# Second adder layer in per-image halves: split first units and a new order of the small products

## The diff under test

The first 12 units of DVE and the first 7 of ACT in layer two are each split into two of 256 elements, one for each image. The halves of image 0 begin as soon as image 0 is in `t2p`: 6 on DVE ahead of the edges of image 1 and 6 behind them, 4 on ACT ahead of the ReLU of image 1 and 3 behind it. The halves of image 1 and the 53 whole units come after. PE does the three products of `shift_second(0)` together, ahead of layer one's image 1; it does `shift_second(1)` after the first 8 sums of halves, and both passes of `second_sums` behind all the halves. Further, `halves_third`, `mixer` and the products for `mix` move from ahead of layer two to behind it, the product of `half_w3` to just ahead of layer three's sums, and `wvo` to behind layer three (its copies to behind the softmax of block three). Two of the 512-wide matmuls on zeros (`keep_warm`) go: one ahead of layer two, one behind it.

```diff
@@ -45,7 +45,7 @@
 NORM2_CUTS, LATE_CUTS, SHIFT_CUT = (4, 7), (6, 8), 5
-AHEAD, SHIFT_AHEAD = 4, 2
+AHEAD, HALVES, HALVES_FIRST, GATHER_FIRST = 4, (12, 7), (6, 4), 8
 SECOND = (0, 2, 3, 1)
@@ -327,14 +327,17 @@
-        units = [(1, b, os) for b in range(B) for os in range(OS)] + [(2, t, os) for t in range(TAPS) for os in range(OS)] \
-            + [(3, 0, P1 * j + k) for k in range(P1) for j in range(GR)]
         VECTOR, SCALAR = range(2)
...
             return SCALAR if (u in ACT_OUT if layer == 3 else u in ACT_OS) else VECTOR
+        layer2 = [(t, os) for t in range(TAPS) for os in range(OS)]
+        halved = [unit for e in (VECTOR, SCALAR) for unit in [v for v in layer2 if engine(2, v[1]) == e][:HALVES[e]]]
+        units = [(1, b, os, b) for b in range(B) for os in range(OS)] + [(2, t, os, b) for b in range(B) for t, os in layer2 if (t, os) in halved] \
+            + [(2, t, os, None) for t, os in layer2 if (t, os) not in halved] + [(3, 0, P1 * j + k, None) for k in range(P1) for j in range(GR)]
@@ -344,7 +347,11 @@
         def layer_units(layer, e, b=None):
-            return [(tap, u, i) for l, tap, u, on, i in numbered if l == layer and on == e and (b is None or tap == b)]
+            return [(tap, u, i) for l, tap, u, at, on, i in numbered if l == layer and on == e and at == b]
+        def window(tap, b=None):
+            return t2p[:, slice(0, B) if b is None else b, tap // KX:tap // KX + H, tap % KX:tap % KX + W]
@@ -360,7 +367,7 @@
             for e, used in ((VECTOR, used_dve), (SCALAR, used_act)):
-                eng.wait_ge(used, 1 + max(i for l, tap, _, on, i in numbered if on == e and l == layer and (l > 1 or tap == b)))
+                eng.wait_ge(used, 1 + max(i for l, _, _, at, on, i in numbered if on == e and l == layer and (l > 1 or at == b)))
@@ -622,7 +629,8 @@
                 slot = slot.rearrange("p (b y x) -> p b y x", b=B, y=H) if len(src.shape) == 4 else slot
-                slot = slot.rearrange("p (b n) -> p b n", b=B) if len(src.shape) == 3 else slot
+                slot = slot.rearrange("p (b n) -> p b n", b=B) if len(src.shape) == 3 and src.shape[1] == B else slot
+                slot = rows(slot[:, 0:PX]) if len(src.shape) == 3 and src.shape[1] == H else slot
                 act.activation(slot[:, 0:PX] if len(src.shape) == 2 else slot, src, ACT.Abs, bias=bias, scale=0.5).then_inc(unit_act, 1)
@@ -650,19 +658,25 @@
             act.copy(inside(t2p, 0), rows(bank(0, 2)[:, 0:PX])).then_inc(t2_act, 1)
+            def second_units(b, some):
+                for tap, os, i in layer_units(2, SCALAR, b)[some]:
+                    distance(window(tap, b), n2a[:, tap * OS + os:tap * OS + os + 1], i)
+            act.wait_ge(halves_dve, 2)
+            act.wait_ge(t2_act, 1)
+            second_units(0, slice(0, HALVES_FIRST[SCALAR]))
             first_relu(1)
-            act.wait_ge(wvo_pe, 1)
-            act.copy(wvo[:, :], PB[:, 7, 0:C]).then_inc(wvo_act, 1)
-            act.activation(o_bias, PB[:, 7, C:C + 1], ACT.Identity, bias=col("bo")).then_inc(wvo_act, 1)
-            act.wait_ge(t2_act, 1)
+            second_units(0, slice(HALVES_FIRST[SCALAR], None))
             act.wait_ge(t2_dve, 1)
-            for tap, os, i in layer_units(2, SCALAR):
-                distance(t2p[:, :, tap // KX:tap // KX + H, tap % KX:tap % KX + W], n2a[:, tap * OS + os:tap * OS + os + 1], i)
+            second_units(1, slice(None))
+            second_units(None, slice(None))
             for b in range(B):
...
             act.copy(t3[:, 0:PX], PB[:, 0, 0:PX]).then_inc(t3_act, 1)
+            act.wait_ge(halves_dve, 3)
             act.wait_ge(t3_dve, 1)
@@ -685,6 +699,9 @@
                 act.activation(attn[:, b], fine(b), ACT.Exp, bias=low[:, b:b + 1], scale=-1.0, accum_out=esum[:, b:b + 1]).then_inc(exp2_act, 1)
+            act.wait_ge(wvo_pe, 1)
+            act.copy(wvo[:, :], PB[:, 6, 0:C]).then_inc(wvo_act, 1)
+            act.activation(o_bias, PB[:, 6, C:C + 1], ACT.Identity, bias=col("bo")).then_inc(wvo_act, 1)
             act.wait_ge(own_pe, 1)
@@ -922,6 +939,7 @@
                 slot = slot.rearrange("p (b y x) -> p b y x", b=B, y=H) if len(src.shape) == 4 else slot
+                slot = rows(slot[:, 0:PX]) if len(src.shape) == 3 else slot
                 dve.tensor_scalar(slot[:, 0:PX] if len(src.shape) == 2 and src.shape[-1] == PX else slot, src, w, None, ALU.max).then_inc(unit_dve, 1)
@@ -955,18 +973,25 @@
             dve.tensor_copy(parts[:, 1], bank(1, 3)[:, 0:PX]).then_inc(parts_dve, 1)
+            def second_units(b, some):
+                for tap, os, i in layer_units(2, VECTOR, b)[some]:
+                    distance(window(tap, b), w2a[:, tap * OS + os:tap * OS + os + 1], i)
+            dve.wait_ge(t2_act, 1)
+            second_units(0, slice(0, HALVES_FIRST[VECTOR]))
             edges(1)
-            mixer()
-            halves_third()
+            second_units(0, slice(HALVES_FIRST[VECTOR], None))
             dve.wait_ge(c2_pe, 2)
             dve.tensor_copy(inside(t2p, 1), rows(bank(1, 2)[:, 0:PX])).then_inc(t2_dve, 1)
-            dve.wait_ge(t2_act, 1)
             dve.wait_ge(t2_dve, 1)
-            for tap, os, i in layer_units(2, VECTOR):
-                distance(t2p[:, :, tap // KX:tap // KX + H, tap % KX:tap % KX + W], w2a[:, tap * OS + os:tap * OS + os + 1], i)
+            second_units(1, slice(None))
+            second_units(None, slice(None))
             summed(dve, 2)
...
                 dve.tensor_copy(parts[:, b], PB[:, 4, PX * b:PX * b + PX]).then_inc(parts_dve, 1)
+            halves_third()
+            mixer()
             dve.wait_ge(c3_pe, 2)
@@ -1268,8 +1293,8 @@
-                chosen = [v for v in numbered if v[0] == layer and (b is None or v[1] == b)]
-                for k, (l, tap, u, on, i) in list(enumerate(chosen))[lo:hi]:
+                chosen = [v for v in numbered if v[0] == layer and v[3] == b]
+                for k, (l, tap, u, at, on, i) in list(enumerate(chosen))[lo:hi]:
                     pe.wait_ge(unit_act if on else unit_dve, i + 1)
@@ -1277,7 +1302,7 @@
                     elif l == 2:
-                        ins = add(4, k % GR, sel8[:, u], slot)
+                        ins = add(4, k % GR, sel8[:, u], slot) if at is None else add(4, k % GR, sel8[:, u], slot[:, 0:PX], PX, PX * at)
                     else:
@@ -1349,42 +1374,43 @@
             shift_first(1)
-            shift_second(0, range(0, SHIFT_AHEAD))
+            shift_second(0, range(KX))
             first_layer(1)
-            shift_second(0, range(SHIFT_AHEAD, KX))
             for g in range(GR - 1):
...
             fold_first(1)
+            gather(2, 0, 0, GATHER_FIRST)
+            shift_second(1, range(KX))
+            gather(2, 0, GATHER_FIRST)
+            gather(2, 1)
+            pe.wait_ge(t2_act, 1)
+            second_sums(0, range(TAPS))
+            pe.wait_ge(t2_dve, 1)
+            second_sums(1, range(TAPS))
+            gather(2)
             mm(PB[0:C2, 3, 0:C4], bn(bn_scale, 4, 0, C4).to_broadcast([C4, C2]), ident[0:C4, 0:C4], start=True, stop=True, tile_position=(0, 0))
...
                skip_group_check=True).then_inc(fold_pe, 1)
-            pe.wait_ge(t2_act, 1)
-            second_sums(0, range(TAPS))
-            pe.wait_ge(late_in, 16)
-            mm(PB[:, 7, 0:C], l3[:, 2 * C:3 * C], l3[:, 3 * C:4 * C], start=True, stop=True)
-            mm(PB[:, 7, C:C + 1], l3[:, 3 * C:4 * C], col("bv"), start=True, stop=True).then_inc(wvo_pe, 1)
-            shift_second(1, range(KX))
+            keep_warm(2, 1)
+            for b in range(B):
+                pe.wait_ge(parts_dve, 1 + b + 1)
+                mm(PB[0:P1, 5 + b, 0:PX], fold[:, 0:P1], parts[:, b], start=True, stop=True).then_inc(fold2_pe, 1)
+            keep_warm(2, 2)
+            for b in range(B):
+                pe.wait_ge(a2_act, b + 1)
+                mm(PB[:, b, 0:PX], shift3, a2[:, b], start=True, stop=True).then_inc(c3_pe, 1)
             pe.wait_ge(halves_dve, 3)
...
             mm(PB[:, 3], half_w3[:, :], ones, start=True, stop=False, skip_group_check=True)
-            keep_warm(0, 1)
-            pe.wait_ge(t2_dve, 1)
-            second_sums(1, range(TAPS))
-            gather(2)
-            keep_warm(2, 2)
-            for b in range(B):
-                pe.wait_ge(parts_dve, 1 + b + 1)
-                mm(PB[0:P1, 5 + b, 0:PX], fold[:, 0:P1], parts[:, b], start=True, stop=True).then_inc(fold2_pe, 1)
-            keep_warm(2, 2)
-            for b in range(B):
-                pe.wait_ge(a2_act, b + 1)
-                mm(PB[:, b, 0:PX], shift3, a2[:, b], start=True, stop=True).then_inc(c3_pe, 1)
             mm(PB[:, 3], half_t3[:, :], a2[:].rearrange("p b n -> p (b n)"), start=False, stop=False, skip_group_check=True)
             gather(3)
+            pe.wait_ge(late_in, 16)
+            mm(PB[:, 6, 0:C], l3[:, 2 * C:3 * C], l3[:, 3 * C:4 * C], start=True, stop=True)
```

(10 more changed lines are left out.)

## What the kernel has to compute

```python
def adder_conv(x, w, stride=1, pad=0):
    Cout, Cin, k, _ = w.shape
    p = _patches(x, k, stride, pad)
    B, CKK, Ho, Wo = p.shape
    pf = p.reshape(B, CKK, Ho * Wo).transpose(0, 2, 1)
    wf = w.reshape(Cout, CKK)
    out = jax.lax.map(lambda wr: -jnp.sum(jnp.abs(pf - wr), axis=-1), wf)
    return out.transpose(1, 0, 2).reshape(B, Cout, Ho, Wo)
...
out = adder_conv(shift_conv(x, w1s), w1a)
out = jax.nn.relu(bn(out, g1, b1, m1, v1))
out = adder_conv(shift_conv(out, w2s, stride=1, pad=1), w2a, pad=1)
out = jax.nn.relu(bn(out, g2, b2, m2, v2))
out = adder_conv(shift_conv(out, w3s), w3a)
out = bn(out, g3, b3, m3, v3)
return jax.nn.relu(out + x)
```

## The kernel as it stood

| | |
|---|---|
| time, median of 3 (lowest to highest) | 162.28 us (161.95 to 162.46) |
| profiled execution: its own time, span of the slowest core | 162.21 us, 160.4 us |
| spans of the 8 cores | 159.7 to 160.4 us |
| granted TensorE clock by core | 0.989 to 1.000 |
| PE busy | 151.9 us (95% of the span), 1317 matmuls |
| DVE busy | 124.7 us (78%) |
| ACT busy | 97.5 us (61%) |
| chain that ended last | PE 81%, DVE 13%, ACT 2% |

### One profiled run, no edit

The page is one execution under the profiler, slowest core; times in us unless marked ns, Lnnn a source line. Parts: engine busy times, 40 slices in busy tenths (PEclk is TensorE's granted clock), DMA queues, the critical chain, the costliest instruction groups (busy, mean ns, idle before and its releaser), DMA issues.

```text
span 160.4 us, 3342 instructions; the slowest of 8 cores (159.7 to 160.4 us)
## 1 busy us (share of the span) xinstructions
PE 151.9 (95%) x1317; PEld 96.4 (60%) x1317; DVE 124.7 (78%) x314; ACT 97.5 (61%) x218; POOL 24.7 (15%) x50
## 2 busy tenths in 40 slices
PE   6988999899999999999999999999999996999993
PEld 2676665466897887654655443455555453768772
DVE  1796688999689999664699993799999996243782
ACT  3887559733252353452499992799999994440280
POOL 6296060940000031000000000000000004510000
PEclk9999999999999999999999999999999999999999
DMA  3712894000000000000000000000000000000001
GB/s 101 234 59 66 208 270 166 2 4 0 4 0 4 0 0 0 0 0 4 0 2 4 0 0 0 0 4 2 0 0 4 0 0 2 4 2 0 0 0 65
DMA packets 2357, 4.86 MB, mean 30 GB/s; under 512 B 483, under 2 KB 1317, under 8 KB 2341
## 3 DMA queue, kind: packets, MB, share of 16 engines
q1 hardware_dynamic: 2063, 4.37, 9.4%
q10 hardware_dynamic: 278, 0.27, 0.5%
HBM read 4.32 MB, written 0.32 MB: 29 GB/s over the span
## 4 chain that ended last, share of the span: by engine, by line
PE 81%; DVE 13%; ACT 2%; issue 2%; POOL 0%; POOLq 0%
PE PB L1277 19%; PE PB L1267 15%; PE PB L1243 9%; PE PB L1045 4%; PE PB L1404 4%; DVE x L728 3%; DVE prob L843 2%; PE PB L1255 2%; PE PB L1309 2%; PE PB L1107 2%; PE PB L1445 2%; PE PB L1069 1%; PE PB L1237 1%; ACT prob L534 1%; PE PB L1453 1%
## 5 line engine op out<-in xcount | busy, mean ns | idle before, releaser
L925 DVE TENSOR_SCALAR prob<-t,adder_pack 128x512 f32<-128x512 f32 (+1 forms) x86 | 33.0, 470 | 0.1
L1277 PE MATMUL PB<-products,adder_pack 128*32 128x512 f32 x104 | 30.5, 603 | 0.4 <-ACT products L626 0.4
L1277 PE MATMUL PB<-prob,adder_pack 128*32 128x512 f32 x152 | 30.6, 597 | 0.0
L626 ACT ACTIVATE products<-PB,n3a 128x512 f32<-128x512 f32 x52 | 30.2, 885 | 0.5 <-DVE t L971 0.5
L1267 PE MATMUL PB<-prob,adder_pack 128*32 128x512 f32 (+1 forms) x110 | 20.8, 561 | 0.0
L1267 PE MATMUL PB<-products,adder_pack 128*32 128x512 f32 (+1 forms) x66 | 19.5, 555 | 0.0
L925 DVE TENSOR_SCALAR prob<-t2p,adder_pack 128x512 f32<-128x512 f32 x45 | 17.9, 488 | 0.1
L626 ACT ACTIVATE products<-t2p,n2a 128x512 f32<-128x512 f32 x27 | 16.8, 722 | 1.5 <-issue 1.5
L1243 PE MATMUL PB<-x2p,ffw 128*128 128x256 f32 x72 | 17.4, 382 | 0.0
L1277 PEld LDWEIGHTS PB<-prob,adder_pack 128*32 128x32 f32 x152 | 13.1, 108 | 5.8 <-DVE prob L925 1.8
L1243 PEld LDWEIGHTS PB<-x2p,ffw 128*128 128x128 f32 x72 | 13.1, 189 | 1.7
(11 more groups left out here) (279 smaller groups left out, 265.6 us busy)
## 6 DMA issues: line engine op xcount, KB each, us to landing
ffw<-in_dw SPq DMA_DIRECT2D x2, 576.0 KB, 6.8
late_pack<-in_late SPq DMA_DIRECT2D x1, 864.0 KB, 9.8
adder_pack<-in_adder SPq DMA_DIRECT2D x1, 407.5 KB, 8.2
attn_pack<-in_attn SPq DMA_DIRECT2D x1, 386.0 KB, 6.0
ffn_pack<-in_ffn SPq DMA_DIRECT2D x1, 320.0 KB, 3.0
depth_pack<-in_depth SPq DMA_DIRECT2D x1, 274.0 KB, 7.1
x_raw<-in_x SPq DMA_DIRECT2D x2, 128.0 KB, 2.8
pos_rows<-postab SPq DMA_DIRECT2D x1, 256.0 KB, 3.4
```

What stands on the lines that cost most here:

```text
L626: act.activation(slot[:, 0:PX] if len(src.shape) == 2 else slot, src, ACT.Abs, bias=bias, scale=0.5).then_inc(unit_act, 1)
L925: dve.tensor_scalar(slot[:, 0:PX] if len(src.shape) == 2 and src.shape[-1] == PX else slot, src, w, None, ALU.max).then_inc(unit_dve, 1)
L1277: ins = mm(PB[P1 * j:P1 * j + P1, 3], sel32[:, P1 - 1 - u % P1:2 * P1 - 1 - u % P1], slot, start=False, stop=False, tile_position=(0, P1 * ...
```

## On the chip

New time over old: 0.9891, so faster.

The changed kernel takes 160.66 us (median of 4, 160.56 to 160.75), the kernel before 162.33 us on the same chips. The ratio is 0.9891, with a 95% interval of 0.9877 to 0.9906: 1.1% faster; the medians are 1.7 us apart. The profiled execution has a span of 158.8 us (160.4 before), and the granted clock is 0.999 to 1.000 on all cores.

A forecast was written before the change was run, and what follows sets the result against it. VectorE bounds layer two before the change and would end 2.9 us sooner; TensorE then limits, leaving 1.5 to 2.6 us, less 0.2 us for moved work. Forecast 160.1 us, 2.2 us less, range 159.2 to 161.5.

The forecast's parts named there:

- the prediction's own terms: Whole kernel: 1.5 to 2.6 us of VectorE's 2.9 us gain remain, less 0.2 us in all for the moved work.
- VectorE set the pace of layer two: Layer two before the change: VectorE's 45 units, 0.40 us each from 79.04 us, end near 97.0; sums end at 98.1.
- The forecast for it was 75.6 us: Ahead of layer two's whole units: image 1's shift can start behind its edges at 75.6 us, not 77.1.
- the early start: Image 1's shift, 1.4 us long, starts at 75.6 us, so its copy lands near 77.5 instead of 79.0 us.
- VectorE's start: Layer two, image 1: its copy lands near 77.5 us; VectorE then has 12 halves and 33 whole units left.
- TensorE then becomes the tighter one: Layer two's end: TensorE's sums end at 95.5 to 96.6 us, VectorE near 94.1; 1.5 to 2.6 us remain.
- TensorE's total of sums: Layer two: both passes until 83.9 us, then 53 whole units; ends at 96.6 (old pace) or 95.5 (0.22 us each).
- the 2.9 us forecast for VectorE: Layer two: from 77.5 us VectorE has 16.6 us of work and ends near 94.1 us, 2.9 us sooner.
- the hand-over to layer three: Between layers two and three: moved work lands here, 0.2 us off in all; also part of the 163.0 us slower case, chance 0.08.
- the moved work: Behind layer two: about 1.6 us goes into VectorE's 2.4 us gap; 0.2 us taken off in all.
- absorbed as forecast: Layer three: the product of half_w3, 0.86 us, delays the first sums, which the slots should absorb.
- `wvo` fell into waits: Work moved behind layer two: wvo falls into waits; 0.2 us taken off in all for the moved work.

## Review

### Why the prediction was right, and where it missed

**Main cause.** The kernel is about 1.7 us faster (160.66 us against 162.33) because VectorE can begin layer two's work with image 1's data 1.1 us earlier, TensorE no longer has `wvo` and `half_w3` to do at that point, and a quarter of VectorE's units are by then half done. In the traces two thirds of the gain come from TensorE's order, one third from the halves. The measured times say that each part helps, but not how much: TensorE's order alone took off 0.6% (0.4 to 0.9) with VectorE's small work (layer three's weights and `mixer`) left where it was and 0.4% (0.2 to 0.7) with that work moved too, of 1.1% for the whole change. Measured from the start of image 1's first shift product to the last sum of layer two:

| kernel | first unit with image 1, us | last sum, us | time, ratio to before |
|---|---|---|---|
| before | 9.21 | 28.29 | 1 |
| only image 1's shift moved ahead of sums and wvo | 8.05 | 28.86 | 1.0032 |
| only wvo and half_w3 (and one warming matmul) late | 8.61 | 27.71 | 0.9952 |
| and image 0's sums behind the shift (all of TensorE's new order) | 7.96 | 27.06 | 0.9939 |
| and VectorE's small work late | 7.96 | 27.05 | 0.9956 |
| and halves: the change | 8.10 | 26.47 | 0.9891 |
| the change, VectorE's small work back ahead | 9.54 | 27.92 | 0.9976 |
| the change without the sums of the input | 8.10 | 25.59 | 0.9837 |

TensorE's order: 28.29 - 27.06 = 1.23 us. Halves with the small work late: 27.05 - 26.47 = 0.58 us. The first two columns are from one trace each, in which all eight cores agree within 0.03 us. All rows from the third on also have one warming matmul less behind layer two and the three products of image 0's shift together; that last move did not bring image 1's edges forward (cleared 5.86 us behind the mark in the changed kernel, 5.89 before). ScalarE does not set the end: its last unit of layer two ends 1.1 us ahead of VectorE's before (95.87 and 96.95 us) and 1.3 us ahead in the changed kernel (93.87 and 95.13).

**Right: faster, by about the predicted amount.** The prediction said 160.1 us, 159.2 to 161.5; measured 160.66 us. The gain was forecast at 2.2 us and came to 1.7. The 2.2 us do not follow from the prediction's own terms: 1.5 to 2.6 us less 0.2 is 1.3 to 2.4, with the middle at 1.85, nearer to what came.

**Right: in the kernel before, VectorE set the pace of layer two, and the shift of image 1 set when it began.** The 45 units ran unbroken from 79.04 to 96.95 us, right behind the copy of image 1. Of the idle time ahead of that, only 1.19 us was a wait for the shift itself; 1.94 us was a wait for ScalarE's ReLU of image 1, itself behind TensorE's fold, which the prediction did not tell apart. In the changed kernel the shift starts at 75.93 us instead of 77.08. The forecast for it was 75.6 us, when the edges are ready; TensorE was then still at the first eight sums of halves.

**Incomplete: what makes the early shift pay.** The prediction counted the early start as a gain by itself. With only the shift moved the kernel became no faster (ratio 1.0032): units started 1.16 us earlier, but TensorE still had two passes of sums and the small products to do before it could free the first slot, all 8 slots filled, and VectorE stalled 1.64 us. With `wvo`, `half_w3` and the warming matmul moved away as well (1.7 us of TensorE's chain, 79.17 to 80.89 us) the same early start had no stall, and the last sum came 1.80 us sooner (28.86 to 27.06). How much of that each of the three is worth was not measured. With the shift left behind image 0's sums, taking them away gained only what starts the units sooner: from the first unit to the last sum it was 19.10 us with them late and 19.08 before.

**Mis-sized: VectorE's start, by 0.4 us.** The prediction let the copy of image 1 land near 77.5 us. It began there (77.46 us), right behind the twelve halves, and the units of image 1 began at 77.92 us.

**Wrong: "TensorE then becomes the tighter one".** The prediction let VectorE end at 94.1 us and TensorE's total of sums end at 95.5 to 96.6 us. In fact VectorE ended at 95.13 us and the last sum came 1.16 us behind it, as in the kernel before (1.17). From 77.4 us on TensorE's loader still waited 3.0 us for VectorE, in 13 places. With both passes of sums of the layer's input left out, a block of 2.4 us on TensorE, the time fell only from 160.66 to 159.87 us, and the last sum by 0.88 us. What the sums cost is a stall: they stand in one block of 2.4 us between halves and whole units, the slots run full, and VectorE waits 0.73 us. Afterwards VectorE sets the end again. So the loss from the 2.9 us forecast for VectorE was the late start (0.4) and the stall (0.7), less 0.1 because its 45 instructions took 16.5 us and not 16.6. That the last sum (96.29 us) fell inside the forecast 95.5 to 96.6 is luck: on the path that set it, the forecast end of VectorE and these 1.16 us give 95.3, 1.0 us too early, and putting TensorE's total in its place made up for that.

**Right, at a small size: the hand-over to layer three.** The prediction took off 0.2 us in all for the moved work and expected the slots to absorb the product of `half_w3`. Measured from the last sum of layer two to VectorE's first unit of layer three, the hand-over went from 3.66 to 3.80 us. With the fold products and the small work back ahead it was 3.65 us, although `half_w3` stayed late, so the 0.14 us came with the fold products and the small work. `half_w3` was absorbed as forecast: from that first unit to the last sum of layer three both kernels take the same (31.36 and 31.35 us). VectorE's small work fits its gap; its wait for layer three's copy shrank from 2.4 to 1.2 us. From layer three's last sum to the start of VectorE's last instruction it is 24.7 us in each (133.14 to 157.81 us, 131.44 to 156.17), so `wvo` fell into waits.

**The small work was free only as long as VectorE waited.** Ahead of layer two it cost nothing without halves (27.06 against 27.05 us). With halves in the same gap it cost 27.92 - 26.47 = 1.45 us. The prediction named the moved work only for what it costs behind layer two; that the halves pay only if it is moved was not said.

**The price of a half.** Twelve halves took 3.3 us (1.66 + 1.67), 0.28 us each, against 0.40 for a whole unit: a split unit costs VectorE 0.15 us more. The Trainium skill, VectorE: DVE Perf Modes, the section on the TRN2 errata, says that operations on SBUF pay a fixed cost for each instruction, so that many small tiles pay it often. The trace agrees: half the elements take about 70% of the time. For 12 units that is about 1.8 us of added work. It pays because 3.3 us of halves lie in what was waiting time. Against the kernel without halves, VectorE's stretch from image 1's data on is 17.91 - 16.48 = 1.43 us shorter; the later start (0.14) and the stall (0.73) take 0.87 of it back, and 0.56 us remain.

### What to carry to other kernels

Moving a producer earlier pays only if the consumer that frees its ring of slots is free at that moment too: count the consumer's work between the new start and its first release, and compare it with the number of slots times the pace (here 8 x 0.40 = 3.2 us). Here the release came 1.5 us behind the start of the first whole sum. Without halves that sum started 1.64 us behind the first unit, which makes 3.1 us and no stall; with only the shift moved it started 3.4 us behind, which makes 4.9 us and a stall of 1.64. Filler work that is free in a wait stops being free as soon as something useful is put into the same wait, so both edits have to be judged together. Find out which engine sets the end by the waits of the next stage, not by adding up one engine's work: here a block of 2.4 us in mid-stage cost little more than the stall of 0.73 us that it caused.

### What the runs showed of the hardware that was not expected

- A stall behind full slots lasts longer than the block that causes it suggests. With only the shift moved, TensorE's first sum of a whole unit began near 81.7 us, the eighth unit was done at 81.56, and VectorE resumed at 83.20 us. In the changed kernel it resumed at 85.07 us, when the first whole unit's sum had begun at 83.59.

TensorE's timeline with only the shift moved, 77 to 83 us:

```profile
80.81 1.27 PE L1267 MATMUL PB<-t2p,adder_pack 128*32 128x256 f32 x17
81.71 0.62 PE L1267 MATMUL PB<-products,adder_pack 128*32 128x512 f32 x1
81.72 0.62 PE L1267 MATMUL PB<-prob,adder_pack 128*32 128x512 f32 x2
```

The same row of the changed kernel, and of the kernel without halves (core 2):

```profile
83.59 0.62 PE L1292 MATMUL PB<-prob,adder_pack 128*32 128x512 f32 x1
```

```profile
79.17 0.62 PE L1292 MATMUL PB<-prob,adder_pack 128*32 128x512 f32 x2
```

In both kernels with a stall 1.5 us pass from the first matmul's start to VectorE's next unit. Without halves VectorE's ninth unit was due at 77.53 + 8 x 0.40 = 80.7 us, again 1.5 us behind that start, and came without a stall: that order has hardly any room left. The matmuls of one sum are part of the 1.5 us (a sum is two instructions, each shown as 0.6 us long); how much is the matmuls and how much the signal was not measured apart.
